# The relative kernel's network: bias added by DVE, another order of row blocks, two early norms

**Trace summary.** One profiled execution on the slowest core, in us unless ns is written; L12 is line 12 of the kernel. 1 busy time (PEld: TensorE's weight loads), 2 busy tenths in 40 slices (PEclk: granted clock), 3 DMA queues, 4 the chain that ended last, 5 costly groups with the idle time before them and its releaser, 6 DMA issues.

```text
span 2901.8 us, 50397 instructions
## 1 busy us (share of the span) xinstructions
PE 2795.6 (96%) x17050; PEld 2405.1 (83%) x17050; DVE 1945.5 (67%) x3798; ACT 1001.3 (35%) x1901; POOL 346.9 (12%) x303
## 2 busy tenths in 40 slices
PE   8999999999789999799999999999999999999998
PEld 6767877877688889688888888888888888888888
DVE  4456556555578898666667667777766666667674
ACT  5223333333223333323333333333333333333333
POOL 2021001011200000011111111111111111111120
PEclk9999999999999999999999999999999999999997
DMA  3356676676799998622222332222222222222310
GB/s 137 125 169 169 173 211 165 176 205 183 168 294 322 310 329 266 226 66 74 73 72 75 92 89 76 73 72 72 86 83 77 72 72 72 72 72 79 93 47 23
DMA packets 327543, 385.21 MB, mean 133 GB/s; under 512 B 89185, under 2 KB 239457, under 8 KB 321966
## 3 DMA queue, kind: packets, MB, share of 16 engines
q1 hardware_dynamic: 202782, 274.95, 31.1%
q10 hardware_dynamic: 124656, 108.91, 14.1%
HBM read 221.20 MB, written 162.53 MB: 132 GB/s over the span
## 4 chain that ended last, share of the span: by engine, by line
PE 56%; DVE 1%; issue 1%; SPq 0%; DMA 0%; ACT 0%; POOL 0%; DVEq 0%; POOLq 0%
PE work L1032 28%; PE acc L1032 18%; PE ffn L1032 10%; SPq L952 0%; PE ffn L1057 0%; DMA x<-in_fc_wT 0%; DMA x<-w_scratch 0%; DVE zh L1269 0%; DVE u L1266 0%; ACT w_hi L1132 0%; DVE s L1215 0%; DVE zl L1271 0%; DVE xtl L1198 0%; DVE r L1244 0%; DVE w_lo L1221 0%
## 5 line engine op out<-in xcount | busy, mean ns | idle before, releaser
L1153 ACT ACTIVATE u<-work,bu 128x512 f32<-128x512 f32 (+1 forms) x200 | 136.2, 681 | 778.8 <-PE work L1032 702.9
L1301 DVE TENSOR_TENSOR hl<-hf,hh 128x256 fp32r<-128x256 f32 (+1 forms) x400 | 168.0, 420 | 326.0 <-ACT hh L1173 326.0
L688 DVE STREAM_TRANSPOSE T<-xt 128x672 f32<-128x672 f32 x448 | 344.6, 840 | 56.2 <-PE psB L794 51.9
L1032 PE MATMUL work<-xth,wu_hi 128*128 128x512 f32 (+1 forms) x800 | 316.6, 396 | 10.5 <-DVE xtl L1198 10.5
L1032 PE MATMUL acc<-wo_hi,zh 128*128 128x512 f32 x784 | 310.8, 396 | 12.8 <-DVE zl L1271 12.8
L596 PE MATMUL psVA<-wv_hi,xthA 128*128 128x512 f32 x784 | 319.4, 407 | 0.0
L1032 PE MATMUL work<-xtl,wu_hi 128*128 128x512 f32 (+1 forms) x800 | 314.0, 392 | 0.0
L1032 PE MATMUL work<-xth,wu_lo 128*128 128x512 f32 (+1 forms) x800 | 313.7, 392 | 0.0
L596 PE MATMUL psVA<-wv_lo,xthA 128*128 128x512 f32 x784 | 311.2, 397 | 0.0
L596 PE MATMUL psVA<-wv_hi,xtlA 128*128 128x512 f32 x784 | 310.9, 397 | 0.0
L1032 PE MATMUL acc<-wo_hi,zl 128*128 128x512 f32 x784 | 310.8, 396 | 0.0
(11 more groups left out here) (133 smaller groups left out, 5550.4 us busy)
## 6 DMA issues: line engine op xcount, KB each, us to landing
y_scratch<-yB ACTq DMA_DIRECT2D x128, 392.0 KB, 8.4
xA<-in_x SPq DMA_DIRECT2D x98, 256.0 KB, 3.4
xt_scratch<-xtA SPq DMA_DIRECT2D x98, 256.0 KB, 3.5
xt<-xt_scratch SPq DMA_DIRECT2D x24, 1024.0 KB, 7.6
x<-in_x SPq DMA_DIRECT2D x24, 1024.0 KB, 5.2
out<-r SPq DMA_DIRECT2D x24, 1024.0 KB, 5.2
y<-y_scratch SPq DMA_DIRECT2D x232, 98.0 KB, 2.7
xt<-rel_kernel SPq DMA_DIRECT2D x256, 74.5 KB, 7.1
```

What stands on the lines that cost most here:

```text
L688: tr = nc.vector.transpose(turned[:, :, jj], windows)
L1032: mm = nc.tensor.matmul(out, a[p], b[q], start=(first and i == 0), stop=(last and i == 2))
L1153: nc.scalar.activation(u[:, m % 2, 0:n], work[m % 2][:, 0:n], ACT.Silu, bias=bu[:, m:m + 1]).then_inc(u_ready, 1)
L1301: nc.vector.tensor_tensor(hl[:, m % HR, 0:pairs], hf[:, m % 2, 0:pairs], hh[:, m % HR, 0:pairs].bitcast(F32), ALU.subtract).then_inc(hl_re ...
```

**Starting point.**

| what | us |
|---|---|
| time, median of 3 runs (lowest, highest) | 2921.53 (2915.27, 2927.14) |
| the profiled execution: its time, its span | 2903.6, 2901.8 |
| TensorE busy, whole span | 2795.6 (96%) |
| DVE, ScalarE, GpSimd busy, whole span | 1945.5, 1001.3, 346.9 |
| TensorE busy in 40 to 60 us, 60 to 80 us, 140 to 160 us | 18.95, 18.96, 13.15 of 20 each |
| first bias product, and layer 2's first bias product, at | 24.05, 49.46 |
| output layer's first product at, wait ahead of it | 95.94, 2.67 |
| end of the last copy of stage one, first norm of stage two at | 153.04, 153.82 |
| first transposes at, wait ahead; second at, wait ahead | 156.28, 3.86; 159.96, 2.99 |
| first product of the values at | 160.73 |

**Computes.**

```python
r = pos @ rpe_pos_w + rpe_pos_b
for w, b in ((rpe_w1, rpe_b1), (rpe_w2, rpe_b2), (rpe_w3, rpe_b3)):
    r = relu(simple_rms_norm(r)) @ w + b      # r * rsqrt(mean(r*r) + 1e-6)
r = relu(simple_rms_norm(r)) @ rpe_out_w + rpe_out_b
a = r * gamma ** dist
...
v = silu(layernorm(x) @ Wv + bv)              # the next stage
```

**Modification.** DVE adds bias times R while it takes a layer's products from PSUM to SBUF (`pre`), and the matmuls with the bias are gone; R now has all 128 partitions, so the sum of squares is made for all of them. ScalarE's relu and square read `pre` and no longer the banks (in the first layer they still read the banks), and one of its two relus is gone: DVE takes the relu again in the instruction that makes the low part. A layer's row blocks 0 and 1 first run over the input blocks 0 to 2, and then over block 3. A bank pair is free when DVE has read it. The layer norms of x's first two tiles are made in this stage, between the last uses of DVE, instead of at the start of the next.

```diff
-        bias = sb("mlp_bias", [1, L - 1, E])
+        bias = sb("mlp_bias", [P, (L - 1) * EC])
...
+            def bank_free(use):
+                if use < EC:
+                    pe.wait_ge(lo_ready, use + 1)
+                    pe.wait_ge(squared, use + 1)
+                else:
+                    pe.wait_ge(pre_ready, 2 * (use - EC + 1))
+
+            def products(l, m, n, weights, ks):
+                c = slice(m * P, (m + 1) * P)
+                for k in ks:
+                    if m == 0 and n == 0:
+                        pe.wait_ge(lo_ready, EC * (l - 1) + k + 1)
+                    mm = three(banks[2 * ((EC * l + m) % 3) + n][:, 0:HW], [t[:, k, c] for t in weights],
+                               [half(t[:, k, :], n) for t in H[(l - 1) % 2]], k == 0, k == EC - 1)
+                return mm
+
+            def sum_squares(l, done):
+                pe.wait_ge(added, EC * l)
+                for i in range(2):
+                    if l > 1:
+                        pe.wait_ge(rooted, 2 * (l - 2) + i + 1)
+                    nc.tensor.matmul(banks[6 + i][:, 0:HW], ones[:], half(T, i), start=True, stop=True).then_inc(done, 1)
+
             pe.wait_ge(pos_loaded, 48)
-            for l in range(L):
-                if l:
-                    pe.wait_ge(w_lo, l)
-                for m in range(EC):
-                    use = EC * l + m
-                    c = slice(m * P, (m + 1) * P)
-                    out = [banks[2 * (use % 3) + n][:, 0:HW] for n in range(2)]
-                    if use >= 3:
-                        pe.wait_ge(relu_ready, 2 * (use - 2))
-                        pe.wait_ge(squared, use - 2)
+            for m in range(EC):
+                if m >= 3:
+                    bank_free(m - 3)
+                for n in range(2):
+                    nc.tensor.matmul(banks[2 * (m % 3) + n][:, 0:HW], pos_w[:, m * P:(m + 1) * P], half(pos, n),
+                                     start=True, stop=True).then_inc(prod, 1)
+            pe.wait_ge(ones_set, 1)
+            for l in range(1, L + 1):
+                weights, made, done = (w[(l - 1) % 2], prod, summed) if l < L else (wout, a_prod, col_summed)
+                pe.wait_ge(w_lo, l if l < L else len(pieces))
+                for m in range(2):
+                    bank_free(EC * l + m - 3)
                     for n in range(2):
-                        if l == 0:
-                            nc.tensor.matmul(out[n], pos_w[:, c], half(pos, n), start=True, stop=True).then_inc(prod, 1)
-                            continue
-                        for k in range(EC):
-                            if m == 0 and n == 0:
-                                pe.wait_ge(lo_ready, EC * (l - 1) + k + 1)
-                            three(out[n], [t[:, k, c] for t in w[(l - 1) % 2]], [half(t[:, k, :], n) for t in H[(l - 1) % 2]],
-                                  k == 0, False)
-                        if m == 0 and n == 0:
-
-                            if l == 1:
-                                pe.wait_ge(ones_set, 1)
-                            pe.wait_ge(added, EC * l)
-                            for i in range(2):
-                                if l > 1:
-                                    pe.wait_ge(rooted, 2 * (l - 2) + i + 1)
-                                nc.tensor.matmul(banks[6 + i][0:1, 0:HW], ones[:, 0:1], half(T, i),
-                                                 start=True, stop=True).then_inc(summed, 1)
-                    if l:
-
-                        if m == 0:
-                            pe.wait_ge(bias_loaded, 16 * (L - 1))
-                            pe.wait_ge(rooted, 2 * l)
-                        for n in range(2):
-                            nc.tensor.matmul(out[n], bias[:, l - 1, c], half(R, n), start=False, stop=True).then_inc(prod, 1)
-
-            pe.wait_ge(w_lo, len(pieces))
-            for m in range(DC):
-                c = slice(m * P, (m + 1) * P)
-                for n in range(2):
-                    if m >= 3:
-                        pe.wait_ge(a_scaled, 2 * (m - 3) + n + 1)
-                    elif n == 0:
-
-                        pe.wait_ge(relu_ready, 2 * EC * L)
-                        pe.wait_ge(squared, EC * L)
-                    for k in range(EC):
-                        if m == 0 and n == 0:
-                            pe.wait_ge(lo_ready, EC * (L - 1) + k + 1)
-                        mm = three(banks[2 * (m % 3) + n][:, 0:HW], [p[:, k, c] for p in wout],
-                                   [half(p[:, k, :], n) for p in H[(L - 1) % 2]], k == 0, k == EC - 1)
-                    mm.then_inc(a_prod, 1)
-                if m == 0:
-                    pe.wait_ge(added, EC * L)
-                    pe.wait_ge(rooted, 2 * (L - 1))
-                    for i in range(2):
-                        nc.tensor.matmul(banks[6 + i][:, 0:HW], ones[:], half(T, i), start=True, stop=True).then_inc(col_summed, 1)
+                        products(l, m, n, weights, range(EC - 1))
+                for m in range(2):
+                    for n in range(2):
+                        products(l, m, n, weights, range(EC - 1, EC)).then_inc(made, 1)
+                    if m == 0:
+                        sum_squares(l, done)
+                for m in range(2, EC if l < L else DC):
+                    if m == 2 or l < L:
+                        bank_free(EC * l + m - 3)
+                    for n in range(2):
+                        if l == L and m >= 3:
+                            pe.wait_ge(a_scaled, 2 * (m - 3) + n + 1)
+                        products(l, m, n, weights, range(EC)).then_inc(made, 1)
...
-                        nc.scalar.activation(half(R, n), banks[6 + n][0:1, 0:HW], ACT.Sqrt, scale=1.0 / E).then_inc(rooted, 1)
+                        nc.scalar.activation(half(R, n), banks[6 + n][:, 0:HW], ACT.Sqrt, scale=1.0 / E).then_inc(rooted, 1)
                 for m in range(EC):
                     use = EC * l + m
-                    if use >= 2:
-                        act.wait_ge(lo_ready, use - 1)
-                    act.wait_ge(prod, 2 * use + 2)
                     bank = [banks[2 * (use % 3) + n][:, 0:HW] for n in range(2)]
-                    for dst in (relu[:, use % 2], H[l % 2][0][:, m]):
-                        for n in range(2):
-                            ins = nc.scalar.activation(half(dst, n), bank[n], ACT.Relu)
-                        ins.then_inc(relu_ready, 1)
+                    if l == 0:
+                        act.wait_ge(prod, 2 * use + 2)
+                    else:
+                        act.wait_ge(pre_ready, 2 * (use - EC + 1))
+                    for n in range(2):
+                        ins = nc.scalar.activation(half(H[l % 2][0][:, m], n), half(pre[:, use % 2], n) if l else bank[n], ACT.Relu)
+                    ins.then_inc(hi_ready, 1)
                     if use >= 2:
                         act.wait_ge(added, use - 1)
                     for n in range(2):
-                        ins = nc.scalar.activation(half(sq[:, use % 2], n), bank[n], ACT.Square)
+                        ins = nc.scalar.activation(half(sq[:, use % 2], n), half(pre[:, use % 2], n) if l else bank[n], ACT.Square)
                     ins.then_inc(squared, 1)
...
+            nc.gpsimd.memset(env.minus_half[:], -0.5).then_inc(half_set, 1)
+            pool.wait_ge(half_set, 1)
+            for s in range(2):
+                inverse_root(nc, pool, env, s, s)
...
-                    dve.wait_ge(relu_ready, 2 * (use + 1))
-                    nc.vector.tensor_tensor(H[l % 2][1][:, m, :], relu[:, use % 2], H[l % 2][0][:, m, :].bitcast(F32),
-                                            ALU.subtract).then_inc(lo_ready, 1)
+                    bank = [banks[2 * (use % 3) + n][:, 0:HW] for n in range(2)]
+                    if l:
+                        if m == 0:
+                            dve.wait_ge(bias_loaded, 16)
+                            dve.wait_ge(rooted, 2 * l)
+                        if use >= EC + 2:
+                            dve.wait_ge(hi_ready, use - 1)
+                            dve.wait_ge(squared, use - 1)
+                            dve.wait_ge(lo_ready, use - 1)
+                        for n in range(2):
+                            dve.wait_ge(prod, 2 * use + n + 1)
+                            nc.vector.scalar_tensor_tensor(out=half(pre[:, use % 2], n), in0=half(R, n), scalar=bias[:, EC * (l - 1) + m:EC * (l - 1) + m + 1],
+                                                           in1=bank[n], op0=ALU.mult, op1=ALU.add).then_inc(pre_ready, 1)
+                        dve.wait_ge(pre_ready, 2 * (use - EC + 1))
+                    dve.wait_ge(hi_ready, use + 1)
+                    if l == 0:
+                        dve.wait_ge(squared, use + 1)
+                    for n in range(2):
```

(85 more changed lines are left out.)

**Outcome.** Change in run time: -0.33%.

| | before | after |
|---|---|---|
| time, median (lowest, highest), us | 2918.32 (2910.39, 2927.14), 9 runs | 2908.68 (2902.06, 2914.43), 9 runs |
| after / before | | 0.9967, 95% interval [0.9953, 0.9982] |
| span of the profiled execution, us | 2901.8 | 2904.7 |

A forecast was written before the change was run, and what follows sets the result against it. The prediction took TensorE's order to set the pace in the first 154 us, which add to the end as they are. Its terms summed to 19 - 9 + 3 + 3.5 = 16.5 us gained: 2905 us, range 2893 to 2917.

The forecast's parts named there:

- A gain of over 0.5%: Whole kernel: faster by over 0.5% given chance 0.56, within 0.5% 0.40, slower 0.04.
- three layers of about 19 us instead of 25.4: Hidden layers of the first stage: bias products gone, DVE's chain no longer hidden; three layers save 19 us.
- weight splits on GpSimd: First stage: three splits hold DVE's subtraction on a chain that waits for DVE; 9 us back.
- earlier start and shorter wait ahead of the output layer: First layer's earlier start gives 1 us, the shorter wait ahead of the output layer 2 us.
- two norms made early: Start of the values: norms made early take about 3.5 us off, where first transposes waited 3.86 and 2.99 us.
- The layer of 19 us: One layer: four blocks on DVE less overlap, then third and fourth row blocks' products, sum of squares, root; about 19 us.
- the price of the splits: GpSimd's weight splits: three on a chain that waits for DVE, about 3 us each, 9 us back.
- way to a slower kernel: Every split holds DVE its full 4.57 us, TensorE's clock falls: 18 + 17 us lost against 25 gained, 2931 us; slower 0.04.
- the 3 us for the layers' ends: First stage: 1 us from the first layer's earlier start, 2 us from the shorter wait ahead of the output layer.

**Why the prediction came out as it did.**

The kernel was predicted to gain 16.5 us and gained 9.6 (2918.32 to 2908.68 us, ratio 0.9967, interval 0.9953 to 0.9982): the right direction and within the range, with a gain too large by more than half. A gain of over 0.5% was called the likelier outcome; it was 0.33%. The trace lets each term be read apart, by when a layer's root of the summed squares begins, when the network ends, and when the next stage's first product begins (layers 1 to 3 are the three hidden layers behind the first, each from its root to the next). There the gain is 6.5 us, so the sum was further off than the time:

| term | predicted, us | measured in the profiled execution, us |
|---|---|---|
| three layers of about 19 us instead of 25.4 | -19 | -18.9 (19.12 in the layer with no split on DVE's chain, 19.13 in all three with the splits moved) |
| weight splits on GpSimd | +9 | +15.0 (5.1 in layer 1, 9.9 in layer 2) |
| earlier start and shorter wait ahead of the output layer | -3 | +1.0 |
| two norms made early | -3.5 | -3.64 |
| sum at the values' first product | -16.5 | -6.5 |

**The main cause of the measured outcome.** The bias products are gone from TensorE, about 1.6 us for each of twelve row blocks, but what takes their place is a chain on DVE that nobody waited for before: bias, a wait for ScalarE's relu, low part, sum of squares, 3.9 us a row block, starting only at the layer's root. That makes a layer 19.1 us, a gain of 6.3 us each. Four fifths of it were then lost to the weight splits, the subtractions with which GpSimd makes the low parts of the next weights, in layers 1 and 2. With the same operations and only the splits moved to where DVE waits for a root, or reads PSUM, the three layers took 19.13 us each and the kernel 2894.16 us, ratio to before 0.9900 (0.9871 to 0.9929): about 15 us of gain that the change left behind.

**The layer of 19 us was right.** It is 12.1 us from the root until DVE has the low part of the third row block, 6.15 us for the 36 products that wait for it, and 0.8 us for the sum of squares up to the next root. DVE's fourth row block is hidden behind those products.

**The step that failed first is the price of the splits: three at about 3 us each.** That three would fall on the chain was right, and so, nearly, was the hold: DVE's low parts were held 3.0 us in layer 1, and 3.1 and 4.3 us in layer 2, 10.5 us in all. What the sum put at nothing is TensorE's clock behind the waits that follow; the prediction had named it only in its way to a slower kernel. In layer 2 the products behind the third low part began 7.45 us later after the root than in layer 3, and then took 8.6 us instead of 6.15, at a granted clock of 0.50 from 66 to 75 us: 9.9 us together. In layer 1, at 0.51 from 40.6 to 45 us, 14 products started every 0.305 us instead of every 0.167, which is about 1.9 of its 5.1 us. So about 4.4 of the 15.0 us are the lower clock. With one more subtraction on GpSimd in layer 3, a hold of 2.5 us on DVE made that layer 5.0 us longer, with the clock at 0.50 behind the wait.

In layer 1 the split was also late as weights: TensorE, now without the bias products, came to it at 35.9 us, and it ended at 40.55, a wait of 4.72 us; before, TensorE came at 42.35, when it had ended. With that split alone moved into the first layer, layer 1 took 19.13 us instead of 24.25. That takes away the late weights and the hold of 3.0 us together, and no run parts them there. As a hold of 2.5 us alone cost 5.0 us, the hold may have been enough by itself.

The hold itself has a rule. The Trainium skill, SBUF — State Buffer, section "Who interferes with whom", says that a DVE instruction with two SBUF inputs contends with a GpSimd instruction that reads SBUF, and that one with at most one SBUF input, outside DVE's modes that use two ports, does not. The trace agrees on both sides: the low part with two operands in SBUF took 4.02 and 8.42 us beside splits instead of 0.99, and the bias addition, which takes the products from PSUM, took 1.10 us inside a split, as it does without one.

**The second step that failed is the 3 us for the layers' ends.** TensorE did start layer 1 0.7 us earlier (16.08 instead of 16.77), but the sum of squares now stands behind 42 products instead of 12, which the prediction put at nothing for this first root: it came at 26.26 us instead of 21.34, and DVE's chain with it, 4.9 us lost. The output layer's start gave 4.5 us back, more than the 2 us forecast. In the kernel before, the last root came 29.9 us after the one ahead of it instead of 25.4: the sum of squares stood there behind 24 products instead of 12, behind a wait of 2.67 us and a clock of 0.66 from 95 to 100 us. The output layer then lost 0.6 us, with a wait of 1.80 us for DVE to scale earlier products that was not there before, and a lower clock behind it.

**The norms were right**: from the network's end to the values' first product 29.74 us before, 26.10 after, and 29.74 again with the norms put back. As a time this is too small to be seen (2910.16 us with them put back, ratio to before 0.9977, 0.9953 to 1.0002).

**From -6.5 us to -9.6 us.** The interval of the measured gain, about 5 to 14 us, holds the trace's 6.5 us. Part of the difference may be the execution that was profiled. Its output layer took 29.5 us, at a clock of 0.66 from 105 to 110 us; in three profiled variants with the same output layer (norms put back, one split moved, one subtraction added) the clock stayed at 1.00 there, and it took 27.9 to 28.0 us. How often each happens over executions was not measured, and the rest is open. That what is gained in the first stage is gained at the end, as the prediction took for granted, can't be read from single executions, in which everything behind the values' first product took 2,741 to 2,760 us. The times bear it out within their spread: with the splits moved that product came 21.7 us earlier than before, and the time was 25.5 us shorter, with an interval of about 21 to 38.

**What to carry to other kernels.**

Work taken from the engine that sets the pace makes everything behind it come due sooner: ask of each buffer that was ready just in time (here weights 2.3 us ahead of their use) whether it still is. Work moved to DVE is priced with the GpSimd work that runs at that time, by its operands: here an instruction with two operands in SBUF waited for the end of a GpSimd operation that reads SBUF (4.02 us instead of 0.99), and one that took its products from PSUM didn't (1.10 us). And a wait of TensorE of a few us is priced with the slower products behind it, which here doubled a hold of 2.5 us.

**What was not expected of the hardware.**

Two splits on GpSimd that follow each other without a gap (56.42 to 61.03 and 60.99 to 65.80 us) did not shut DVE out from end to end. Of the two instructions of one low part, the first ended at 61.43 us and the second at 66.19, each about 0.4 us after the end of a split, and the second split took 4.81 us where others took 4.5 to 4.6. So the two engines took turns, and a low part of two instructions was held twice, 7.4 us in all.

In none of the waits of 1.5 us for a low part at the layers' ends did the clock fall (1.00 from 20 to 70 us with the splits moved), while it was at half behind waits of 4.00, 4.40 and 4.72 us. Behind the wait of 1.8 us in the output layer it fell in two of the executions (0.66 from 105 to 110 us in the kernel after, 0.72 from 90 to 96 us with the splits moved) and stayed at 1.00 in three others (the norms put back, the split of layer 2's weights moved, and one subtraction added).
